# Sorting tokens to experts: four column multiplies by immediate numbers in place of one multiply by a table, on GpSimd

## The chip, the cores and the metric

The kernel runs on one core of one Trainium2 chip. A time is the device time of one execution in microseconds (us), and a kernel's time is the median of its executions. The profile comes from one execution, and its span is the stretch from the first to the last instruction that the profiler recorded. PE is TensorE, PEld its weight load, DVE is VectorE, ACT is ScalarE, POOL is GpSimd, SP is SyncE.

## The reference, cut to what matters

The model is four gated layers, each an attention and a feed-forward part, over x of shape (4, 1024, 256). The change lies in the third feed-forward part, a mixture of 16 experts where each of the 4096 tokens goes to its two best experts:

```
logits = (xt @ Wr + br) / TEMP
probs = jax.nn.softmax(logits, axis=-1)
w, idx = jax.lax.top_k(probs, TOP_K)
w = w / jnp.clip(jnp.sum(w, axis=-1, keepdims=True), 1e-09)
comb = comb.at[jnp.arange(T)[:, None], idx].add(w)
h = jax.nn.gelu(jnp.einsum('td,edh->teh', xt, W1) + b1, approximate=False)
o = jnp.einsum('teh,eho->teo', h, W2) + b2
y = xt + jnp.einsum('teo,te->to', o, comb)
```

The kernel does not compute all 16 experts for all tokens. It sorts the 8192 pairs of token and expert by expert into 79 tiles of 128 slots, and runs each tile through the weights of its one expert.

## The kernel before, in words

The function `stage_l2_ffn` has these steps in order. First all 32 tiles of 128 tokens are normalised, and PE computes the router's logits while SP loads the weights of the 16 experts (lines 2540 and 2542) and then the second bias, spread over 128 partitions (line 2545). DVE picks the two best experts of each token and counts each pair's slot among the 79 x 128 sorted slots. `slot_j` holds the tile (0 to 78) and `slot_p` the place in the tile (0 to 127), for 64 columns of 128 pairs (KT = 64).

Then comes the sort, which this document calls the loop of groups. It inverts the map from pairs to slots by matrix products of one-hot rows, in NCH = 16 groups of GR = 4 columns:

- DVE compares `iota_j` with `slot_j` (line 2621, 4 x 79 = 316 elements): `ohj`, the one-hot of the tile. Then it compares `iota_p` with `slot_p` (line 2625, 4 x 128 = 512 elements): `ohp`, the one-hot of the place. Both inputs of both lie in SBUF.
- ACT multiplies `ohj` by the partition number into the left half of `ident` (line 2856). POOL multiplies `ohj` by the column's number plus one, taken from the table `code`, into the right half of `ident` (line 2707).
- PE multiplies `ohp` transposed by `ident`, four products of 158 columns a group, all 64 added into one bank (line 2775).

All these tiles have two buffers (u = g % 2) and lie inside `moe_w1e`, the name that the trace shows. The order is set by semaphores. DVE writes `ohj` of group g only when ACT and POOL are done with group g - 2 (`part_ready`, `code_ready`), and `ohp` of group g when PE is done with group g - 2 (`inv_ps`). POOL starts group g when `ohj_ready` says so and PE is done with group g - 2. PE needs `ohp_ready`, `part_ready` and `code_ready` of its own group.

After the loop DVE copies the sums out (line 2639) and makes the row and token numbers (lines 2641 to 2644). POOL then starts the gathers of tokens (line 2715), and the 79 tiles run through the experts (lines 2791, 2803, 2813 on PE).

The line with the operands that the change touches:

```
nc.gpsimd.tensor_tensor(ident[:, u, :, ET:2 * ET], ohj[:, u, :, :], code[:, at].unsqueeze(2).to_broadcast((P, GR, ET)),
                        ALU.mult).then_inc(s.code_ready, 1)
```

Before the loop POOL writes its tables once: line 2686 to 2699, with `code` at line 2693. `IOTAS` is the count of `iota_ready` that DVE, ACT and PE wait for.

Three other places with GpSimd work serve as rows below: line 612 (a multiply with a spread operand, like line 2707), line 2070 (the same kind, on POOL and on DVE), and lines 854 and 2200 (copies, one operand from SBUF).

Of the kernel before, what the change touches and what calls it, by code (L numbers as in the profile page):

```python
# [8 lines left out]
BF16 = mybir.dt.bfloat16  # L9
# [3 lines left out]
ALU = mybir.AluOpType  # L13
# [3 lines left out]
P = 128  # L17
# [79 lines left out]
def scope(nc, name):  # L97


    ctx = ExitStack()  # L100
    g = Names(ctx=ctx)
    sems = []

    def end():
        if sems:
            nc.clear_and_free_semaphores(sems)
            nc.all_engine_barrier()

    def sem(n):
        sems.append(nc.alloc_semaphore(name=f"{name}_{n}"))  # L110
        return sems[-1]

    ctx.callback(end)
    g.sb = lambda n, shape, dt=F32: ctx.enter_context(nc.sbuf_tensor(f"{name}_{n}", shape, dt))
    g.ps = lambda n, shape, dt=F32: ctx.enter_context(nc.psum_tensor(f"{name}_{n}", shape, dt))
    g.sem = sem
    return g
# [1870 lines left out]
def unrolled(n, parts):  # L1988


    lead = max(x for _, x in parts)
    for s in range(-lead, n):
        for part, x in parts:
            if 0 <= s + x < n:
                part(s + x, (s + x) % 2)
# [448 lines left out]
ET = (B * S * TOP - EXPERTS) // P + EXPERTS  # L2444
# [3 lines left out]
def stage_l2_ffn(nc, io, sh):  # L2448
# [10 lines left out]
    s = scope(nc, "moe")  # L2459
    HC = HID // P  # L2460
    KT = TOP * T
    RES = TOP * B * S
    NX, XN, GR, QT = 4, 16, 4, 4
    NCH = KT // GR
    with s.ctx:
# [21 lines left out]
        ohj = half[:, 2 * GR * P:2 * GR * P + 2 * GR * ET].rearrange("p (u n j) -> p u n j", u=2, n=GR)  # L2487
        ident = half[:, 2 * GR * (P + ET):2 * GR * (P + 3 * ET)].rearrange("p (u n j) -> p u n j", u=2, n=GR)
# [3 lines left out]
        tgw = s.sb("tgw", [P, TOP, T])  # L2492
        keep, keep_b = s.sb("keep", [P, T]), s.sb("keep_b", [P, T])
        iota_e, pcol = s.sb("iota_e", [P, EXPERTS]), s.sb("pcol", [P, 1])
        iota_p, iota_j, code = s.sb("iota_p", [P, P], BF16), s.sb("iota_j", [P, ET], BF16), s.sb("code", [P, KT], BF16)
        tri, onesb = s.sb("tri", [P, P], BF16), s.sb("onesb", [P, P], BF16)
        n_own, e_col = s.sb("n_own", [P, EXPERTS], BF16), s.sb("e_col", [P, 1], BF16)
        tiles_i = s.sb("tiles_i", [P, EXPERTS], I32)
        tiles, begin, base, begun = (s.sb(n, [P, EXPERTS]) for n in ("tiles", "begin", "base", "begun"))
# [17 lines left out]
        results_loaded = [[s.sem(f"results_loaded{k}_{q}") for q in range(T // QT)] for k in range(TOP)]  # L2517
        y_stored = (s.y_stored0, s.y_stored1)
        tg = sh.gates[:, 6:7]
        IOTAS = 8  # L2520

        def xn(t):
            k = t % XN
# [2 lines left out]
        def gathered(t):  # L2526
            return xin[:, (t % NX) * D:(t % NX + 1) * D]

        with nc.Block() as block:
            @block.sync  # L2530
            def _(sp):
                sp.dma_start(wr[:, :, :], weight_view(io.L2_ffn_Wr)).then_inc(s.small_loaded, 16)
                sp.dma_start(br[:, :], io.L2_ffn_br.unsqueeze(1)).then_inc(s.small_loaded, 16)
                sp.dma_start(b1[:, :], io.L2_ffn_b1_cols).then_inc(s.w_loaded, 16)
                for e in range(EXPERTS):
                    if e == EXPERTS - 2:
                        sp.wait_ge(s.lgt_ps, T // QT)
                    if e == EXPERTS - 1:
                        sp.wait_ge(s.lg_ps, T // QT)
                    sp.dma_start(w1[:, e * DC * HID:(e + 1) * DC * HID].rearrange("p (c n) -> p c n", c=DC),  # L2540
                                 weight_view(io.L2_ffn_W1[e])).then_inc(s.w_loaded, 16)
                    sp.dma_start(w2[:, e * HC * D:(e + 1) * HC * D].rearrange("p (c n) -> p c n", c=HC),
                                 weight_view(io.L2_ffn_W2[e])).then_inc(s.w_loaded, 16)
                sp.wait_ge(s.ranked, 1)
                sp.dma_start(b2r[:, :], io.L2_ffn_b2.rearrange("e d -> (e d)").partition_broadcast(P)).then_inc(s.b2_loaded, 16)

                sp.wait_ge(s.w1e_ready, ET)
                sp.wait_ge(s.y_stored0, 16 * ((ET + 1) // 2))
                sp.wait_ge(s.y_stored1, 16 * (ET // 2))
                for q in range(T // QT):  # L2550
                    for k in range(TOP):
                        at = (k * T + q * QT) * P
                        sp.dma_start(results[:, k, q * QT:(q + 1) * QT, :],
                                     ys[at:at + QT * P, :].rearrange("(t p) d -> p t d", p=P)).then_inc(results_loaded[k][q], 16)

            @block.vector
            def _(dve):
# [26 lines left out]
                c.link(nc.vector.tensor_copy(idx[:, :].rearrange("p (k t) -> p k t", k=TOP), i8[:, :, 0:TOP].rearrange("p t k -> p k t")))  # L2584
                dve.wait_ge(s.iota_ready, IOTAS)
                c.link(nc.vector.tensor_tensor(oh, idx[:, :].rearrange("p (k t) -> p k t", k=TOP).unsqueeze(2).to_broadcast((P, TOP, EXPERTS, T)),
# [96 lines left out]
            @block.gpsimd  # L2683
            def _(pool):
                c = Chain(pool, s.iota_ready)
                c.link(nc.gpsimd.memset(resets, 1.0))
                nc.gpsimd.memset(resets.rearrange("p (e t) -> p e t", e=EXPERTS)[:, :, 0], 0.0).then_inc(s.iota_ready, 1)
                nc.gpsimd.iota(iota_e[:, :], [[1, EXPERTS]], base=0, channel_multiplier=0, allow_small_or_imprecise_dtypes=True)
                nc.gpsimd.iota(pcol[:, :], [[0, 1]], base=0, channel_multiplier=1, allow_small_or_imprecise_dtypes=True).then_inc(s.iota_ready, 1)
                nc.gpsimd.iota(iota_p[:, :], [[1, P]], base=0, channel_multiplier=0, allow_small_or_imprecise_dtypes=True)  # L2690
                nc.gpsimd.iota(iota_j[:, :], [[1, ET]], base=0, channel_multiplier=0,
                               allow_small_or_imprecise_dtypes=True).then_inc(s.iota_ready, 1)
                nc.gpsimd.iota(code[:, :], [[1, KT]], base=1, channel_multiplier=0,
                               allow_small_or_imprecise_dtypes=True).then_inc(s.iota_ready, 1)
                nc.gpsimd.iota(spare[:, :], [[P, ET]], base=RES + P, channel_multiplier=1,
                               allow_small_or_imprecise_dtypes=True).then_inc(s.iota_ready, 1)
                c.n = 6
                c.link(nc.gpsimd.memset(onesb[:, :], 1.0))
                c.link(nc.gpsimd.affine_select(out=tri[:, :], in_=onesb[:, :], compare_op=ALU.is_gt, fill=0.0, base=0, pattern=[[1, P]],
                                               channel_multiplier=-1))  # L2700

                for g in range(NCH):
                    u, at = g % 2, slice(g * GR, (g + 1) * GR)
                    pool.wait_ge(s.ohj_ready, g + 1)
                    if g >= 2:
                        pool.wait_ge(s.inv_ps, g - 1)
                    nc.gpsimd.tensor_tensor(ident[:, u, :, ET:2 * ET], ohj[:, u, :, :], code[:, at].unsqueeze(2).to_broadcast((P, GR, ET)),
                                            ALU.mult).then_inc(s.code_ready, 1)

                pool.wait_ge(s.rows_ready, 1)  # L2710

                def gather(t, u):
                    if t >= NX:
                        pool.wait_ge(s.et_ps, t - NX + 1)
                    nc.gpsimd.indirect_dma_start(out=gathered(t), out_offset=None, in_=xnd,  # L2715
                                                 in_offset=bass.IndirectOffsetOnAxis(ap=token[:, t:t + 1], axis=0)).then_inc(xs_loaded[t % NX], 16)

                def store(t, u):
                    pool.wait_ge(s.y_ready, t + 1)
                    nc.gpsimd.indirect_dma_start(out=ys, out_offset=bass.IndirectOffsetOnAxis(ap=row[:, t:t + 1], axis=0),  # L2720
                                                 in_=y[:, u, :], in_offset=None).then_inc(y_stored[u], 16)

                unrolled(ET, [(gather, NX), (store, 0)])
                pool.wait_ge(s.y_stored0, 16 * ((ET + 1) // 2))
                pool.wait_ge(s.y_stored1, 16 * (ET // 2))
                pool.wait_ge(s.kept, T)
                for t in range(T):
                    pool.wait_ge(s.scaled, t + 1)
                    nc.gpsimd.tensor_tensor(x_tile(sh, t), x_tile(sh, t), results[:, 0, t, :], ALU.add).then_inc(s.summed, 1)

            @block.tensor
            def _(pe):
# [30 lines left out]
                unrolled(T // QT, [(front, 2), (logits, 1), (back, 0)])  # L2763
                pe.wait_ge(s.iota_ready, IOTAS)
                pe.wait_ge(s.own_ready, 1)
# [54 lines left out]
            def _(act):  # L2820
# [28 lines left out]

                act.wait_ge(s.iota_ready, IOTAS)  # L2850
                for g in range(NCH):
# [172 lines left out]
```

## Time and profile before

| what | value |
|---|---|
| median of 3 runs | 1966.88 us (1962.58 to 1968.02) |
| the profiled execution's own time | 1966.81 us |
| its span | 1964.8 us |
| busy: PE, PEld, DVE | 84%, 64%, 58% |
| busy: ACT, POOL | 45%, 16% |
| mean granted TensorE clock | 0.929 of full |

The shares are averages over eight stages with different limits. The loop of groups lies between 1123.7 and 1149.7 us of the span, and what happens there is read from the views of that stretch.

### The profile page before, as it was taken

What the parts mean: (1) busy time and instruction counts of PE and PEld (TensorE: products, weight loads), DVE (VectorE), ACT (ScalarE), POOL (GpSimd) and SP (SyncE); (2) the same over time, 40 slices, a digit from 0 to 9 for tenths busy, and PEclk for the clock granted to TensorE, in tenths of its full rate; (3) what the DMA queues carried; (4) which work ended last, traced back from release to release, by engine and by line L of the source; (5) the groups of instructions that cost most, each with busy time, mean ns of one, the idle gap of its engine ahead of it and who ended that gap; (6) DMA issues with size and microseconds to landing.
All of it is one profiled execution on the core that took longest, in us unless ns stands there. A gap on an engine that the chain in (4) does not pass through costs nothing. (4 is left out here: it accounts for less than half of the span.)

```text
span 1964.8 us, 29987 instructions
## 1 busy us (share of the span) xinstructions
PE 1655.1 (84%) x10149; PEld 1254.3 (64%) x10149; DVE 1147.5 (58%) x2495; ACT 888.6 (45%) x1803; POOL 321.5 (16%) x359
## 2 busy tenths in 40 slices
PE   7894688896689996899997669999954999969998
PEld 5452245555566675688886359999953888854446
DVE  4664567775435646888887753322237889841115
ACT  2233567664432220255664345555543666523213
POOL 0000000000000000411110055555553111101110
PEclk9897799998879998999999779999986999979999
DMA  5001000002000000100000932222243000010002
GB/s 152 1 1 44 0 0 1 1 1 91 25 1 1 1 1 9 29 1 2 2 1 3 376 127 73 71 71 71 73 150 87 2 1 2 1 46 1 1 0 86
DMA packets 64428, 78.77 MB, mean 40 GB/s; under 512 B 14763, under 2 KB 54239, under 8 KB 63903
## 3 DMA queue, kind: packets, MB, share of 16 engines
q1 hardware_dynamic: 46599, 49.19, 7.6%
q0 software_dynamic: 7584, 20.72, 3.3%
q10 hardware_dynamic: 10104, 7.01, 1.2%
q8 instruction: 84, 1.38, 0.3%
q14 instruction: 57, 0.47, 0.1%
HBM read 58.16 MB, written 18.74 MB: 39 GB/s over the span
## 5 line engine op out<-in xcount | busy, mean ns | idle before, releaser
L2803 PEld LDWEIGHTS moe_bank<-moe_xt,moe_w1e 128*128 128x128 f32 x1264 | 154.8, 193 | 5.7 <-DVE moe_xt L2651 1.7
L2803 PE MATMUL moe_bank<-moe_xt,moe_w1e 128*128 128x128 f32 x1264 | 155.4, 277 | 1.1 <-DVE moe_xt L2651 1.1
L2813 PE MATMUL moe_bank<-moe_w,moe_xin 128*128 x632 | 149.3, 379 | 0.0
L2877 ACT ACTIVATE moe_xin<-moe_bank,moe_b 128x128 f32<-128x128 f32 x316 | 90.4, 368 | 125.1 <-PE moe_bank L2803 125.1
L376 PE MATMUL l0f_hb<-l0f_xt,l0f_w 128*128 128x512 f32 x256 | 125.9, 624 | 5.4 <-DVE l0f_a L307 3.8
L1078 POOL TENSOR_TENSOR all_x<-all_x,l1f_bias 128x256 f32 x32 | 23.1, 724 | 649.9 <-DVE l1f_xn L190 649.9
L2813 PEld LDWEIGHTS moe_bank<-moe_w,moe_xin 128*128 128x128 f32 x632 | 114.0, 190 | 12.3
L195 DVE BATCH_NORM_STATS2 all_stats<-all_x 128x6 f32<-128x256 f32 (+1 forms) x256 | 104.0, 421 | 8.4
L2660 DVE TENSOR_TENSOR moe_y<-moe_bank,moe_b2r 128x256 f32<-128x256 f32 x79 | 33.5, 425 | 118.7 <-PE moe_bank L2813 118.7
L2720 POOL DMA_INDIRECT moe_results<-moe_y,moe_row x79 | 78.0, 987 | 124.7 <-DVE moe_y L2660 121.5
L2651 DVE COPY moe_xt<-moe_bank 128x256 f32<-128x256 f32 x79 | 33.6, 425 | 106.2 <-PE moe_bank L2791 106.2
L1892 PE MATMUL l3f_bank<-l3f_xt,l3f_wx 128*128 128x512 f32 x192 | 87.0, 604 | 0.0
L1967 ACT ACTIVATE l3f_gate<-l3f_bank,l3f_bg 128x512 f32<-128x512 f32 x48 | 32.9, 687 | 115.1 <-PE l3f_bank L1900 105.4
L2868 ACT ACTIVATE moe_w1e<-moe_w 128x1024 f32 x79 | 83.4, 1057 | 2.7 <-issue 1.7
L2327 PE MATMUL l2x_o_bank<-l2x_vrow,l2x_pt 128*128 128x136 f32 (+1 forms) x640 | 81.3, 282 | 0.0
L2715 POOL DMA_INDIRECT moe_xin<-moe_inputs,moe_token x79 | 76.8, 972 | 26.3 <-PE moe_bank L2791 21.6
L2327 PE MATMUL l3x_o_bank<-l3x_vrow,l3x_pt 128*128 128x136 f32 (+1 forms) x640 | 81.0, 282 | 0.0
L376 PEld LDWEIGHTS l0f_hb<-l0f_xt,l0f_w 128*128 128x128 f32 x256 | 46.9, 200 | 48.7 <-issue 47.7
L2327 PEld LDWEIGHTS l2x_o_bank<-l2x_vrow,l2x_pt 128*128 128x128 f32 (+1 forms) x640 | 77.3, 192 | 0.4
L2327 PEld LDWEIGHTS l3x_o_bank<-l3x_vrow,l3x_pt 128*128 128x128 f32 (+1 forms) x640 | 77.1, 191 | 0.4
L305 DVE SCALAR_TENSOR_TENSOR l0f_a<-l0f_hb,l0f_cw,l0f_a 128x1023 f32<-128x1023 f32 x32 | 41.0, 1282 | 61.5 <-ACT l0f_a L487 61.5
L1816 DVE TENSOR_TENSOR l3f_prod<-l3f_gate,l3f_ct 128x512 f32<-128x512 f32 x12 | 8.3, 692 | 95.0 <-ACT l3f_gate L1967 95.0
(473 smaller groups left out, 3802.3 us busy)
## 6 DMA issues: line engine op xcount, KB each, us to landing
moe_w<-in_L_ffn_W SPq DMA_DIRECT2D x32, 512.0 KB
moe_w<-moe_results SPq DMA_DIRECT2D x16, 512.0 KB, 8.8
all_x<-in_x SPq DMA_DIRECT2D x4, 1024.0 KB, 14.0
out_x<-all_x SPq DMA_DIRECT2D x8, 512.0 KB, 2.9
l0f_w<-in_L_ffn_w_T SPq DMA_DIRECT2D x2, 1024.0 KB
moe_inputs<-moe_xin ACTq DMA_DIRECT2D x8, 256.0 KB, 7.6
moe_inputs<-moe_w1e ACTq DMA_DIRECT2D x8, 256.0 KB, 7.9
moe_b2r<-in_L_ffn_b SPq DMA_DIRECT2D x1, 2048.0 KB, 13.8
```

The costliest lines, as they stand in the source:

```text
L195: return nc.vector.bn_stats(sh.stats[:, ds(t * 6, 6)], x_tile(sh, t))
L305: k.link(nc.vector.scalar_tensor_tensor(a[:, u, 1:S], h[:, 0:S - 1], cw[:, m, 0:1], a[:, u, 1:S], ALU.mult, ALU.add))
L376: ins = nc.tensor.matmul(hb[g % 2][:, half * 512:(half + 1) * 512], w1[:, d, m * P:(m + 1) * P], xt[:, b % 2, d, half * 512:(half + 1) * 5 ...
L1892: ins = nc.tensor.matmul(bank[3 * m + k][:, :], wx[:, k, c, m * P:(m + 1) * P], xt[:, c, b * S + j * G:b * S + (j + 1) * G], start=(c == 0 ...
L2327: ins = nc.tensor.matmul(o_bank[:, m * VW:(m + 1) * VW], pt[0:rows(i), u, n, j * P:(j + 1) * P], vrow[0:rows(i), ds((t // TB) * (DC * NV * ...
L2651: nc.vector.tensor_copy(xt[:, u, :], bank[3 * u][:, 0:D]).then_inc(s.et_ready, 1)
L2715: nc.gpsimd.indirect_dma_start(out=gathered(t), out_offset=None, in_=xnd, in_offset=bass.IndirectOffsetOnAxis(ap=token[:, t:t + 1], axis=0 ...
L2720: nc.gpsimd.indirect_dma_start(out=ys, out_offset=bass.IndirectOffsetOnAxis(ap=row[:, t:t + 1], axis=0), in_=y[:, u, :], in_offset=None).t ...
L2803: ins = nc.tensor.matmul(out, w1e[:, at:at + P], xt[:, u, c * P:(c + 1) * P], start=(c == 0), stop=(c == DC - 1))
L2813: ins = nc.tensor.matmul(bank[4 + u][:, 0:D], ht[:, u, c * P:(c + 1) * P], w2[:, ds(e * (HC * D) + c * D, D)], start=(c == 0), stop=(c == ...
L2868: nc.scalar.activation(w1e[:, u * DC * HID:(u + 1) * DC * HID], w1[:, ds(e * (DC * HID), DC * HID)], ACT.Copy).then_inc(s.w1e_ready, 1)
L2877: ins = nc.scalar.activation(ht[:, u, m * P:(m + 1) * P], bank[1 + u][:, m * P:(m + 1) * P], ACT.Gelu, bias=b1[:, ds(e * HC + m, 1)])
```

## The change

The table `code` goes, with the instruction that filled it and its count in `iota_ready`. In the loop, POOL's one multiply of 316 elements by a spread table becomes four multiplies of 79 elements, one a column, each with the column's number as an immediate. The semaphore `code_ready` is raised by the fourth.

```diff
-        iota_p, iota_j, code = s.sb("iota_p", [P, P], BF16), s.sb("iota_j", [P, ET], BF16), s.sb("code", [P, KT], BF16)
+        iota_p, iota_j = s.sb("iota_p", [P, P], BF16), s.sb("iota_j", [P, ET], BF16)
...
-        IOTAS = 8
+        IOTAS = 7
...
-                nc.gpsimd.iota(code[:, :], [[1, KT]], base=1, channel_multiplier=0,
-                               allow_small_or_imprecise_dtypes=True).then_inc(s.iota_ready, 1)
...
-                c.n = 6
+                c.n = 5
...
                 for g in range(NCH):
-                    u, at = g % 2, slice(g * GR, (g + 1) * GR)
+                    u = g % 2
                     pool.wait_ge(s.ohj_ready, g + 1)
                     if g >= 2:
                         pool.wait_ge(s.inv_ps, g - 1)
-                    nc.gpsimd.tensor_tensor(ident[:, u, :, ET:2 * ET], ohj[:, u, :, :], code[:, at].unsqueeze(2).to_broadcast((P, GR, ET)),
-                                            ALU.mult).then_inc(s.code_ready, 1)
+                    for n in range(GR):
+                        ins = nc.gpsimd.tensor_scalar(ident[:, u, n, ET:2 * ET], ohj[:, u, n, :], float(g * GR + n + 1), None, ALU.mult)
+                    ins.then_inc(s.code_ready, 1)
```

## Rows read from the trace of the kernel before

**Rows 1.** The page: the span, and each engine's busy time.
```profile
span 1964.8 us, 29987 instructions
...
PE 1655.1 (84%) x10149; PEld 1254.3 (64%) x10149; DVE 1147.5 (58%) x2495; ACT 888.6 (45%) x1803; POOL 321.5 (16%) x359
```

**Rows 2.** Busy time by stretch (start:end us, length, engines, PEclk, DMA, GB/s): the loop.
```profile
1123.70:1149.70 26.00, 11.02 (x65) 6.53 (x65) 24.45 (x37) 10.43 (x18) 17.41 (x16) 0.50 0.73 263
```

**Rows 3.** Who waited for whom, 1120 to 1160 us (total us, times, longest).
```profile
PE moe_bank L2775 <- POOL moe_w1e L2707: 21.6, 16, 8.5
...
DVE moe_found L2639 <- PE moe_bank L2775: 1.4, 1, 1.4
```

**Rows 4.** Timeline of all engines, mid-loop (start us, length us, engine, line, operation).
```profile
1138.51 0.68 DVE L2625 TENSOR_TENSOR moe_w1e<-moe_iota_p,moe_slot_p 128x512 bf16<-128x512 bf16 x1
1138.63 0.57 ACT L2856 ACTIVATE moe_w1e<-moe_w1e,moe_pcol 128x316 bf16<-128x316 bf16 x1 [0.95 <-DVE moe_w1e L2621]
1138.67 1.09 POOL L2707 TENSOR_TENSOR moe_w1e<-moe_w1e,moe_code 128x316 bf16<-128x316 bf16 x1 [0.42 <-DVE moe_w1e L2621]
1139.12 0.99 DVE L2621 TENSOR_TENSOR moe_w1e<-moe_iota_j,moe_slot_j 128x316 bf16<-128x316 bf16 x1
...
1139.91 0.69 PE L2775 MATMUL moe_bank<-moe_w1e 128*128 128x158 bf16 x4 [0.83 <-POOL moe_w1e L2707]
1140.03 0.68 DVE L2625 TENSOR_TENSOR moe_w1e<-moe_iota_p,moe_slot_p 128x512 bf16<-128x512 bf16 x1
```

**Rows 5.** Timeline of DVE, the first two groups.
```profile
1123.73 0.49 DVE L2621 TENSOR_TENSOR moe_w1e<-moe_iota_j,moe_slot_j 128x316 bf16<-128x316 bf16 x1 [0.21 <-DVE moe_slot_j L2612]
1124.14 0.68 DVE L2625 TENSOR_TENSOR moe_w1e<-moe_iota_p,moe_slot_p 128x512 bf16<-128x512 bf16 x1
1124.74 1.00 DVE L2621 TENSOR_TENSOR moe_w1e<-moe_iota_j,moe_slot_j 128x316 bf16<-128x316 bf16 x1
```

**Rows 6.** Line 2707's instructions (ns min/median/max, first and last start us).
```profile
L2707 POOL TENSOR_TENSOR moe_w1e<-moe_w1e,moe_code x16: 1017/1092/1095, 1124.4 to 1147.8; 128x316 bf16<-128x316 bf16 x16
```

**Rows 7.** Timeline of POOL: one copy in another stage.
```profile
1501.25 0.45 POOL L2200 COPY l3x_vrow<-l3x_ones_row 128x320 f32<-128x320 f32 x1 [12.73 <-DMA l3x_ones_row<-in_head_rows]
```

**Rows 8.** Line 2070's instructions, on POOL and on DVE.
```profile
L2070 POOL TENSOR_TENSOR l2x_kbd<-l2x_kt,l2x_hm x6: 1218/1221/1227, 858.7 to 988.9; 128x616 f32<-128x616 f32 x6
...
L2070 DVE TENSOR_TENSOR l2x_kbd<-l2x_kt,l2x_hm x2: 794/796/799, 832.1 to 832.8; 128x616 f32<-128x616 f32 x2
L2070 DVE TENSOR_TENSOR l3x_kbd<-l3x_kt,l3x_hm x2: 787/869/951, 1501.4 to 1502.3; 128x616 f32<-128x616 f32 x2
```

**Rows 9.** Timeline of POOL: three copies in a row, and the tables ahead of the loop.
```profile
48.10 1.75 POOL L854 COPY l0x_rhs<-l0x_crest 128x512 f32<-128x512 f32 x3
...
1079.20 0.18 POOL L2693 IOTA moe_code<- 128x64 bf16 x1
...
1079.76 0.33 POOL L2699 TENSOR_SCALAR_AFFINE_SELECT moe_tri<-moe_onesb 128x128 bf16<-128x128 bf16 x1
```

**Rows 10.** Busy time by stretch again (columns as in Rows 2).
```profile
1139.00:1142.00 3.00, 1.34 (x9) 0.80 (x8) 3.00 (x5) 1.10 (x3) 2.15 (x3) 0.50 0.73 311
1142.00:1145.00 3.00, 1.34 (x9) 0.80 (x8) 3.00 (x5) 1.10 (x3) 2.15 (x3) 0.50 0.03 11
```

**Rows 11.** The instructions of lines 612, 2200 and 854, on POOL.
```profile
L612 POOL TENSOR_TENSOR l0x_p<-l0x_p,l0x_ri x8: 703/704/731, 46.8 to 147.2; 128x308 f32<-128x308 f32 x8
...
L2200 POOL COPY l2x_vrow<-l2x_ones_row x1: 451/451/451, 831.5 to 831.5; 128x320 f32<-128x320 f32 x1
...
L854 POOL COPY l0x_rhs<-l0x_crest x4: 607/608/635, 39.5 to 49.2; 128x512 f32<-128x512 f32 x4
```

**Rows 12.** Timeline of all engines, the end of the loop.
```profile
1147.77 1.09 POOL L2707 TENSOR_TENSOR moe_w1e<-moe_w1e,moe_code 128x316 bf16<-128x316 bf16 x1 [0.42 <-DVE moe_w1e L2621]
...
1149.73 0.32 DVE L2639 COPY moe_found<-moe_bank 128x158 f32<-128x158 f32 x1 [1.44 <-PE moe_bank L2775]
...
1151.41 1.17 POOL L2715 DMA_INDIRECT moe_xin<-moe_inputs,moe_token  x1 [2.55 <-DVE moe_token L2644]
```

## The prediction

> **What bounds the kernel now.** The page first: PE is busy for 84% of the span, POOL for 16% [rows 1]. These are averages over eight stages, so the stage of the change has to be read alone. The stretch of the loop of groups is 26.0 us long; there DVE is busy 24.45 us, POOL 17.41, PE 11.02 and ACT 10.43, and PE's granted clock is 0.50, the lower of its two levels (1.2 of 2.4 GHz) [rows 2]. So DVE and POOL are the ones to look at. The waits say that PE stood for 21.6 us, in 16 waits, for line 2707 on POOL, and that what follows the loop waited for PE [rows 3]. The loop is on the path: nothing of the 79 expert tiles can start before its end, and all 26 us of it count.
>
> The timeline shows what one group is made of [rows 4]. `ohp` starts at 1138.51 and again at 1140.03: 1.52 us a group. In that, `ohp` ends at 1139.19. POOL's multiply, which started at 1138.67, ends at 1139.76, 0.57 after it. The next `ohj` started at 1139.12, but ends at 1140.11, 0.35 after POOL. So the three stand in a row: `ohp` 0.60 (from the end of `ohj` before it, 1138.59 by the same period), POOL 0.57, `ohj` 0.35, sum 1.52. They are not ordered so by any semaphore; an instruction is held until the one ahead of it on the other engine has ended. The first group shows the price without that: its `ohj` took 0.49 us, the second, begun while POOL was at work, 1.00 [rows 5]. POOL's median is 1.092 us [rows 6], where by the price below 316 elements alone would take 0.72.
>
> **Does one operand free it from this?** The trace has an answer. A POOL copy, with one operand from SBUF, ran from 1501.25 to 1501.70 [rows 7]. A DVE multiply of two SBUF operands began at 1501.4 and took 951 ns, where the same form with POOL idle took 796 [rows 8]: it ended about 0.65 after the copy's end, so it was held until then. One operand on POOL's side held DVE just as two do. I take it that the four new instructions and DVE's two comparisons still exclude each other.
>
> **The change part by part.** *Removed ahead of the loop*: the table's instruction, 0.18 us at 1079.20 [rows 9], and POOL's next work is the first group at 1124.4 [rows 6]. Nothing waits for it; nought. The weights' transfers move 311 GB/s from 1139 to 1142 and 11 GB/s after [rows 10]; they neither bound the loop nor would they hold a loop that ended 7 us earlier. The 48 added instructions have no other work behind them on POOL's queue but the gathers, which wait for the loop's result anyway.
>
> *POOL's price.* Reading instructions on POOL fit a constant plus a slope. A spread multiply takes 704 ns for 308 elements and 1221 for 616 [rows 8, 11]: 1.68 ns an element and 187 constant. A copy takes 451 for 320 and 607 for 512 [rows 11]: 0.81 ns an element and 191 constant. So one operand halves the slope, and the constant is the same. One multiply of 316 is 187 + 531 = 718 ns. A multiply by an immediate is not in this trace. Its nearest rows are the copy, and the masking select with one operand, 0.33 us for 128 columns [rows 9], that is 1.1 ns an element. For 79 columns these give 255 and 278 ns. In a row they overlap a little: three copies took 1.75 us [rows 9], so (1.75 - 0.61)/2 = 0.57 each against 0.607. So 0.22 us a column is the price in a row by the copy, 0.24 by the select. Four columns by the copy are 0.88 us, where the one multiply had 0.72: 237 ns of slope saved a group, about 0.45 us of constants added.
>
> The Trainium skill (GPSIMD Engine Reference, Performance pitfalls for Q7 kernels) says that each small read command costs some 102 cycles that do not overlap with the one before, and at its 1.2 GHz that is an estimated 0.085 us. By it a column in a row would be 0.15 us, not 0.22, and the forecast below would fall by some 2 us, to nearly no change. No run here shows such a command alone; the rows of the copies speak for more.
>
> *What of it lies on the path.* Today the constant of POOL's multiply is hidden: it starts 0.08 us after `ohj` and stands behind `ohp` meanwhile, so that only 0.57 counts [rows 4], which is its 0.53 of elements and 0.04. Of the four new ones, each that already stands behind a DVE comparison costs 0.04 + 79 x 0.81 = 0.10 us; each that follows another on POOL costs 0.22. Between two POOL instructions DVE's waiting comparison gets in, I expect, so two of the four are of the first kind and two of the second: 0.64 us, for 0.57. Then there is a new wait. `ohj` of group g + 2 needs `code_ready` of group g, which today comes long before; now POOL is one to two columns behind DVE, and DVE, with `ohp` queued behind that wait, starts about 0.08 us after the signal (the step from the end of `ohj` to POOL's start [rows 4]). Group: 0.60 + 0.35 + 0.64 + 0.08 = 1.67 us for 1.52. With 15 intervals, 15 x 0.15 = 2.3 us. At the end, POOL's last multiply starts at 1147.77 and ends 1.09 later [rows 12]; now after the last `ohj` come `ohp` with 0.60, one column of 0.10 and three of 0.22, 1.36 us for 1.17 (0.08 + 1.09). That is 0.2, and up to a column more when POOL lags: 0.3.
>
> Sum: +2.6 us. The profiled execution has 1966.81 us (its span 1964.8 [rows 1] and 2.0 around it), 0.07 under the median; on the median **1969.5 us**. Bounds: all four columns hidden, 0.42 us, without the new wait, gives 1.37 a group and -2.2 us. All four in full by the select's price, 0.96, and the wait give 1.99 and +7 us.
>
> After the loop nothing changes in length: PE's work starts from the row numbers as before, and the gathers are POOL's own [rows 12].
>
> **The rivals.**
>
> *No exclusion for one operand (faster).* Then DVE would run at its own step: 0.41 and 0.60 between starts, as in the first group [rows 5], 1.01 a group; POOL's 0.88 + 0.08, ACT's 0.57 and PE's 0.69 [rows 4] fit under it. 15 x -0.51 = -7.6 us, 1959.2. For it: it is the one thing that a second operand could have cost. Against: the copy that held DVE [rows 7, 8].
>
> *Every column pays its constant in full, and a DVE comparison gets in between (slower).* The place is POOL's queue inside one group. If the immediate's multiply costs the select's 0.278 us or more and its constant isn't hidden behind DVE's stream, four are 1.1 us on the path; with 0.95 of DVE and the wait of 0.08, 2.14 us a group, 15 x 0.62 = +9, 1976. It decides from a group of 1.9 us on (15 x 0.39 = 5.9), that is, from four columns of 0.22 us of which none is hidden. For it: no row has a POOL multiply by an immediate, and the select costs more than the copy. Against: POOL's constant is seen hidden today.
>
> *The columns keep the pair of engines in their old order* (the four run as one block, DVE behind them): one column of 0.10 and three of 0.22, 0.76 for 0.57, no new wait, +2.9 us and the tail, 1970. It is within the forecast's range and tells only the mechanism apart.
>
> **How the numbers follow.** This kernel's runs lie within 0.28% of each other, so 0.3%, 5.9 us, is about what a measurement can tell from no change. The forecast, with its bounds (1964.7 to 1972.7 for the part within 0.3%), has 0.67, the block included. The slower rival has 0.25, since it needs only a dearer instruction. The faster has 0.08, for it has a row against it. The range goes from 1963.5, the bound of hidden columns with a little of the spread of runs, to 1976, the slower rival's time; outside lie the faster rival and the far end of the slower.
>
> **What would show it.** In the profile after, line 2707's place has 64 POOL instructions of some 0.25 us where nothing holds them. `ohp`'s starts should lie 1.6 to 1.75 us apart, and the loop's stretch should grow from 26.0 to some 28.5 us. `ohj` should no longer take 0.99 in each group but 0.5 to 0.7, and DVE should have idle time ahead of it that is put down to POOL. PE should still wait for POOL. I am wrong on the exclusion if `ohj` stands at 0.49 while POOL is at work and the period is near 1.0; on the price if the columns take over 0.3 with DVE idle; and on the place if the loop's stretch and the total differ by more than the spread of the runs.

## The result, and the profile after

The changed kernel takes 1975.63 us, the median of 6 runs (1969.84 to 1976.76), the kernel before 1967.45 in its 6 runs beside them. The ratio is 1.0039, with an interval of 1.0022 to 1.0056: some 7.7 us slower. In a second comparison (the last run below) it was 1.0048, 1.0027 to 1.0069. The profiled execution has 1975.64 us, 8.8 over the profiled one of before.

The stretch from the first comparison to the first gather holds the difference. Busy time by stretch, of the kernel before and of the changed one (start:end us, length, then PE, PEld, DVE, ACT, POOL, PEclk, DMA, GB/s):

```profile
1123.73:1151.41 27.68, 11.02 (x65) 6.53 (x65) 25.70 (x42) 11.29 (x19) 17.41 (x17) 0.50 0.68 247
```

```profile
1122.88:1159.65 36.77, 11.03 (x65) 6.50 (x65) 21.77 (x42) 11.29 (x19) 31.12 (x65) 0.50 0.52 188
```

It is 9.1 us longer, with PE and ACT as busy as before and the same granted clock of 0.50. POOL's busy time rose by 13.7 us and DVE's fell by 3.9. The first comparison started 0.85 us earlier in this execution, and what follows the loop is 0.75 us longer, so the rest of the kernel differs little.

The new line 2706 in the changed kernel's view of one line (ns min/median/max, first and last start):

```profile
L2706 POOL TENSOR_SCALAR moe_w1e<-moe_w1e x64: 414/420/796, 1123.5 to 1156.7; 128x79 bf16<-128x79 bf16 x64
its engine sat idle before it (us, times) until:
  DVE moe_w1e L2621: 44.2, 1
who waited for it (us, times):
  PE moe_bank L2774: 30.7, 16
  DVE moe_w1e L2621: 8.4, 14
```

A column takes 0.42 us, and never less. The one multiply of four columns had a median of 1.092 [rows 6], held by DVE in it. POOL waited for `ohj` once, before the first group, and never again: from then on it works without a pause, and DVE and PE wait for it. DVE's 8.4 us in 14 waits is the wait on `code_ready` that was new. PE's wait rose from 21.6 us [rows 3] to 30.7.

Two groups of the changed kernel, by the timelines of POOL and of DVE (start us, length us); the first from the early part of the loop, the second from the late part:

```profile
1125.91 0.42 POOL L2706 TENSOR_SCALAR moe_w1e<-moe_w1e 128x79 bf16<-128x79 bf16 x1
1126.40 0.42 POOL L2706 TENSOR_SCALAR moe_w1e<-moe_w1e 128x79 bf16<-128x79 bf16 x1
1126.88 0.80 POOL L2706 TENSOR_SCALAR moe_w1e<-moe_w1e 128x79 bf16<-128x79 bf16 x1
1127.74 0.42 POOL L2706 TENSOR_SCALAR moe_w1e<-moe_w1e 128x79 bf16<-128x79 bf16 x1
...
1142.05 0.42 POOL L2706 TENSOR_SCALAR moe_w1e<-moe_w1e 128x79 bf16<-128x79 bf16 x1
1142.44 0.52 POOL L2706 TENSOR_SCALAR moe_w1e<-moe_w1e 128x79 bf16<-128x79 bf16 x1
1142.93 0.42 POOL L2706 TENSOR_SCALAR moe_w1e<-moe_w1e 128x79 bf16<-128x79 bf16 x1
1143.41 0.59 POOL L2706 TENSOR_SCALAR moe_w1e<-moe_w1e 128x79 bf16<-128x79 bf16 x1
...
1125.94 0.56 DVE L2621 TENSOR_TENSOR moe_w1e<-moe_iota_j,moe_slot_j 128x316 bf16<-128x316 bf16 x1 [0.33 <-POOL moe_w1e L2706]
1126.70 0.69 DVE L2625 TENSOR_TENSOR moe_w1e<-moe_iota_p,moe_slot_p 128x512 bf16<-128x512 bf16 x1 [0.20 <-PE moe_bank L2774]
1128.26 0.56 DVE L2621 TENSOR_TENSOR moe_w1e<-moe_iota_j,moe_slot_j 128x316 bf16<-128x316 bf16 x1 [0.86 <-POOL moe_w1e L2706]
...
1142.19 0.49 DVE L2621 TENSOR_TENSOR moe_w1e<-moe_iota_j,moe_slot_j 128x316 bf16<-128x316 bf16 x1 [0.86 <-POOL moe_w1e L2706]
1142.95 0.76 DVE L2625 TENSOR_TENSOR moe_w1e<-moe_iota_p,moe_slot_p 128x512 bf16<-128x512 bf16 x1 [0.27 <-PE moe_bank L2774]
1144.10 0.49 DVE L2621 TENSOR_TENSOR moe_w1e<-moe_iota_j,moe_slot_j 128x316 bf16<-128x316 bf16 x1 [0.38 <-POOL moe_w1e L2706]
```

These answer to [rows 4]. There POOL's multiply ended 0.57 us after `ohp`, and a group took 1.52 us. Here, early, four multiplies of 0.42, one of them held 0.38 by `ohp`, and steps of 0.06 to 0.08 between them make 2.32 us (1128.26 - 1125.94). Late, the holding is 0.10 and 0.17, most multiplies start just before the one ahead has ended, and a group takes 1.91 (1144.10 - 1142.19). In both profiles of this program, this one and that of the last run below, the groups from the third to the ninth take 2.3 us and the later ones 1.91, each counted from one start of `ohj` to the next. This step within the loop was a surprise of its own.

### The profile page after: what moved, and what is told of

Same layout as the page of the kernel before. It is cut to its first block and busy times, and to the rows that moved or that the text cites. A ratio compares the mean times of both kernels' runs of the same rounds, so it can differ in the third digit from the quotient of the medians.

```text
span 1973.8 us, 30034 instructions
## 1 busy us (share of the span) xinstructions
PE 1656.3 (84%) x10149; PEld 1254.5 (64%) x10149; DVE 1143.9 (58%) x2495; ACT 887.8 (45%) x1803; POOL 335.7 (17%) x406
## 5 line engine op out<-in xcount | busy, mean ns | idle before, releaser
L1900 PE MATMUL l3f_bank<-l3f_ct,l3f_wc 128*128 128x512 f32 x144 | 63.8, 592 | 0.0
```

What stands on the lines that cost most here:

```text
L1900: ins = nc.tensor.matmul(bank[3 * m + k][:, :], wc[:, k, c, m * P:(m + 1) * P], ct[:, b % 2, c, j * G:(j + 1) * G], start=False, stop=(c = ...
```

## The experiments

Periods below are the mean of the 15 steps from the first to the last `ohj` of the run's timeline of DVE; by that measure the kernel before has 1.53 us (1123.73 to 1146.70) and the changed one 2.05 (1122.88 to 1153.65). The loop is the stretch from the first `ohj` to the first gather.

### What the instructions cost by themselves

```diff
+ for _ in range(3):
+     for n in range(GR):
+         ins = nc.gpsimd.tensor_scalar(four[:, n, :], one, 3.0, None, ALU.mult)
+     cp.link(ins)
...
+ for _ in range(3):
+     cp.link(nc.gpsimd.tensor_scalar(four[:, :, :], one.unsqueeze(1).to_broadcast((P, GR, ET)), 3.0, None, ALU.mult))
...
```

> The changed kernel with POOL instructions added ahead of the loop of groups, where POOL idles for 44 us: multiplies by an immediate of 79, 158 and 316 columns, copies and two-operand multiplies of 79 columns, a multiply by an immediate in float32 and one by a number from memory. Theory A (the immediate's multiply has a dearer constant, and the copy's slope of 0.81 ns an element): 79, 158 and 316 columns take 0.42, 0.48 and 0.61 us. Theory B (it has the common constant of 0.19 and a dearer slope, 2.9 ns): 0.42, 0.65 and 1.11 us. Theory C (the price is not the instruction's, but of the loop, where DVE holds it): 0.25, 0.32 and 0.45 us. Under all, the copy of 79 takes 0.25 and the two-operand multiply 0.32. The time of the kernel stays that of the changed one, within 2 us.

The view of each added line, in order: the immediate on 79, 158 and 316 columns; the copy; two operands; the immediate in float32; the number from memory.

```profile
L2706 POOL TENSOR_SCALAR moe_found<-moe_onesb x12: 417/486/678, 1076.3 to 1081.9; 128x79 bf16<-128x79 bf16 x12
...
L2710 POOL TENSOR_SCALAR moe_found<-moe_onesb x6: 613/614/676, 1082.6 to 1085.8; 128x158 bf16<-128x158 bf16 x6
...
L2713 POOL TENSOR_SCALAR moe_found<-moe_onesb x3: 999/1002/1003, 1086.5 to 1088.7; 128x316 bf16<-128x316 bf16 x3
...
L2716 POOL COPY moe_found<-moe_onesb x12: 252/256/389, 1089.8 to 1092.7; 128x79 bf16<-128x79 bf16 x12
...
L2720 POOL TENSOR_TENSOR moe_found<-moe_onesb,moe_iota_p x12: 332/376/511, 1093.0 to 1096.9; 128x79 bf16<-128x79 bf16 x12
...
L2724 POOL TENSOR_SCALAR moe_found<-moe_spare x6: 418/425/677, 1097.4 to 1099.7; 128x79 f32<-128x79 f32 x6
...
L2728 POOL TENSOR_SCALAR moe_found<-moe_onesb,moe_pcol x12: 493/494/497, 1100.5 to 1105.9; 128x79 bf16<-128x79 bf16 x12
```

DVE's own work holds some of these, so the least counts. The immediate takes 417, 613 and 999 ns: (999 - 613)/158 = 2.44 and (613 - 417)/79 = 2.48 ns an element, with 222 ns constant. Theory B, the slope, is nearest, and A and C are out: 0.48 and 0.32 for 158 columns are not 0.61. An element by an immediate costs 3.0 times a copy's, and 1.5 times the 1.68 ns of a multiply with a spread second operand. A number from memory makes it dearer still, float32 changes nothing. The copy (0.25) and the two operands (0.33) are as reckoned from the kernel before. The Trainium skill (GPSIMD Engine Reference, Engine selection) calls an operation with one input roughly line-rate on GpSimd. No one rate for one input fits these runs: the multiply's 2.46 ns is three times the copy's 0.81. The kernel's one execution took 1972.91 us, with its loop as in the changed one.

### The split alone, one operand alone

The first of these two is the kernel before with its multiply cut in four:

```diff
- nc.gpsimd.tensor_tensor(ident[:, u, :, ET:2 * ET], ohj[:, u, :, :], code[:, at].unsqueeze(2).to_broadcast((P, GR, ET)),
-                         ALU.mult).then_inc(s.code_ready, 1)
+ for n in range(GR):
+     ins = nc.gpsimd.tensor_tensor(ident[:, u, n, ET:2 * ET], ohj[:, u, n, :],
+                                   code[:, g * GR + n:g * GR + n + 1].to_broadcast((P, ET)), ALU.mult)
+ ins.then_inc(s.code_ready, 1)
```

> The kernel before with the split alone: four two-operand multiplies of 79 columns by the table, none by an immediate. Under A or B, each takes 0.19 + 79 x 1.68 ns = 0.32 us where nothing holds it, four 1.28 in a row, and a group takes 1.6 to 1.8 us for 1.52: the kernel is 2 to 5 us slower than before. Under C (any four instructions fare so) a group takes 1.9 to 2.3 us, and the kernel is as slow as the changed one, 8 us over before.

The view of its line:

```profile
L2708 POOL TENSOR_TENSOR moe_w1e<-moe_w1e,moe_code x64: 309/316/764, 1121.2 to 1149.3; 128x79 bf16<-128x79 bf16 x64
its engine sat idle before it (us, times) until:
  DVE moe_w1e L2621: 44.3, 1
```

In the kernel before, the same view of line 2707 has for this wait:

```profile
  DVE moe_w1e L2621: 51.4, 16
```

Two groups of the split's timeline:

```profile
1132.45 0.52 DVE L2621 TENSOR_TENSOR moe_w1e<-moe_iota_j,moe_slot_j 128x316 bf16<-128x316 bf16 x1 [0.28 <-POOL moe_w1e L2708]
...
1134.24 0.52 DVE L2621 TENSOR_TENSOR moe_w1e<-moe_iota_j,moe_slot_j 128x316 bf16<-128x316 bf16 x1 [0.28 <-POOL moe_w1e L2708]
```

It took 1970.91 us, a ratio of 1.0026 (1.0012 to 1.0041): 5 us slower than before. A group takes 1.75 us on average, 1.79 (1134.24 - 1132.45) once it is steady, and the loop is 31.54 us, 3.9 longer than before and 5.2 shorter than the changed kernel's. The split alone turns POOL from an engine that waits for each group (16 waits before) into one that waits only before the first. It accounts for 3.9 of the loop's 9.1 us.

The second is the changed kernel with one multiply by an immediate:

```diff
- for n in range(GR):
-     ins = nc.gpsimd.tensor_scalar(ident[:, u, n, ET:2 * ET], ohj[:, u, n, :], float(g * GR + n + 1), None, ALU.mult)
- ins.then_inc(s.code_ready, 1)
+ nc.gpsimd.tensor_scalar(ident[:, u, :, ET:2 * ET], ohj[:, u, :, :], float(g * GR + 1), None, ALU.mult).then_inc(s.code_ready, 1)
...
```

The cut part is three lines of DVE behind the loop, which take the rows from the slots' order: the columns' own numbers are left out.

> The changed kernel with one multiply of 316 columns by one immediate a group, so one operand and no split. The columns' own numbers are left out, and rows and tokens are taken from the slots' own order instead, with as many instructions and as many rows moved. Under A it takes 0.61 us alone, 0.43 of it not hidden behind DVE, and a group 0.60 + 0.43 + 0.35 = 1.38 for 1.52: 2 us faster than before. Under B 1.11 alone, a group 1.85 or so, 5 us slower than before. Under C 0.45 alone, a group 1.25, 4 us faster. If one operand is not held by DVE at all, 1.05 to 1.1 a group and 6 to 7 us faster, under A and C.

Its timelines of POOL and of DVE, one group:

```profile
1132.56 1.17 POOL L2705 TENSOR_SCALAR moe_w1e<-moe_w1e 128x316 bf16<-128x316 bf16 x1
...
1132.79 0.72 DVE L2621 TENSOR_TENSOR moe_w1e<-moe_iota_j,moe_slot_j 128x316 bf16<-128x316 bf16 x1
1133.44 0.68 DVE L2625 TENSOR_TENSOR moe_w1e<-moe_iota_p,moe_slot_p 128x512 bf16<-128x512 bf16 x1
1134.04 0.72 DVE L2621 TENSOR_TENSOR moe_w1e<-moe_iota_j,moe_slot_j 128x316 bf16<-128x316 bf16 x1
```

This was a miss. The instruction costs 1.00 us alone, as in B, yet a group takes 1.25 (1134.04 - 1132.79), not 1.85, and the loop is 23.95 us, 3.7 shorter than before. The time is 1962.77 us; the ratio, 0.9984 (0.9967 to 1.0000), doesn't quite clear no change. The reason shows in the rows. `ohj` begins during POOL's multiply and ends at 1133.51, before the multiply does at 1133.73. It is held 0.23 us over its free 0.49, not until POOL's end. In the kernel before it was held 0.50 [rows 4, 5], until POOL's end. So this multiply with one operand holds DVE for a shorter time than the one with two, although the instruction itself is longer. What sets the group here is POOL: 1.17 and a start of 0.08 later are 1.25.

### Four copies, at the price that the forecast took

The same as the run with one immediate, with DVE's three lines behind the loop changed as there, and these lines in place of the multiply:

```diff
+ for n in range(GR):
+     ins = nc.gpsimd.tensor_copy(ident[:, u, n, ET:2 * ET], ohj[:, u, n, :])
+ ins.then_inc(s.code_ready, 1)
```

> Four copies of 79 columns a group in place of the four multiplies, so the columns' numbers are left out; rows and tokens come from the slots' order as in the run with one immediate. This gives the split the price that the forecast took for it: 0.25 us a copy, 0.20 in a row. If the forecast's reckoning was right but for the price, a group takes 0.95 + 2 x 0.10 + 2 x 0.20 + 0.08 = 1.63 us for 1.52, and the kernel is 2 us slower than before. If POOL's chain sets the group, as it does with two-operand columns (4 x 0.27 in a row and 0.7 of holding make 1.79), it is 4 x 0.2 + 0.3 to 0.7 = 1.1 to 1.5, and the kernel is 0 to 6 us faster than before.

The view of its line:

```profile
L2706 POOL COPY moe_w1e<-moe_w1e x64: 249/253/708, 1121.6 to 1145.3; 128x79 bf16<-128x79 bf16 x64
its engine sat idle before it (us, times) until:
  DVE moe_w1e L2621: 44.9, 1
```

The first and the last `ohj` of its loop:

```profile
1120.93 0.49 DVE L2621 TENSOR_TENSOR moe_w1e<-moe_iota_j,moe_slot_j 128x316 bf16<-128x316 bf16 x1 [0.21 <-DVE moe_slot_j L2612]
...
1143.29 0.53 DVE L2621 TENSOR_TENSOR moe_w1e<-moe_iota_j,moe_slot_j 128x316 bf16<-128x316 bf16 x1
```

A group takes 1.49 us on average ((1143.29 - 1120.93)/15), 1.46 and 1.6 by turns, the loop 27.19 for 27.68, and the kernel 1964.87 us: a ratio of 0.9999 (0.9989 to 1.0010). At 0.25 us a column, then, the change would have been free. The forecast's own reckoning, 1.63 for this run, comes out too high, and POOL's chain, 1.1 to 1.5, holds at its upper end. From here to the changed kernel the loop grows by 9.6 us. A copy lacks two things of the multiply, its price and its changing number, and the run with one number, below, parts them: 6.5 us (33.68 - 27.19) go with the dearer instruction, 3.1 with the numbers.

### The step inside the loop

Four runs ask why the early groups take 2.32 us and the late ones 1.91. In the changed kernel the weights' transfers end at the same time as the early part, near 1142 us. So DVE's first group was put behind the last transfer:

```diff
  for k in range(XN // 2):
      dve.wait_ge(xn_stored[k], 16 * (T // XN))
+ dve.wait_ge(s.b2_loaded, 16)
```

> The changed kernel, with DVE waiting for the second bias to land before the first group, so that no transfer runs beside the loop. In the changed kernel a group takes 2.32 us while transfers run and 1.91 after they end, with a step of 0.06 us between POOL's instructions in the first part and of -0.03 in the second. Theory D (the transfers cost POOL 0.09 us at each instruction): 1.91 a group from the second group on, and 16 groups in some 31 us. Rival E (POOL and DVE fall into one of two rhythms by the order of their starts): 2.32 a group at first here too. The kernel as a whole is some 15 us slower than the changed one under D and 19 under E, because of the wait.

DVE's timeline, at three places of its loop:

```profile
1150.52 0.56 DVE L2622 TENSOR_TENSOR moe_w1e<-moe_iota_j,moe_slot_j 128x316 bf16<-128x316 bf16 x1 [0.87 <-POOL moe_w1e L2707]
1152.84 0.56 DVE L2622 TENSOR_TENSOR moe_w1e<-moe_iota_j,moe_slot_j 128x316 bf16<-128x316 bf16 x1 [0.72 <-POOL moe_w1e L2707]
...
1162.13 0.49 DVE L2622 TENSOR_TENSOR moe_w1e<-moe_iota_j,moe_slot_j 128x316 bf16<-128x316 bf16 x1 [0.86 <-POOL moe_w1e L2707]
1164.04 0.49 DVE L2622 TENSOR_TENSOR moe_w1e<-moe_iota_j,moe_slot_j 128x316 bf16<-128x316 bf16 x1 [0.38 <-POOL moe_w1e L2707]
```

No transfer runs from 1142 to 1160 us, and the groups still take 2.32 at first, then 1.91 from the same group on, in a loop of 36.76 us for 36.77. Its one execution took 1994.02 us. The transfers are not it: theory D falls, and the end of the transfers at that moment was chance.

Next, numbers 64 times as large:

```diff
- float(g * GR + n + 1), None, ALU.mult)
+ 64.0 * (g * GR + n + 1), None, ALU.mult)
...
- scalar_tensor_tensor(part, kt, float(P), part, ALU.mult, ALU.add)
+ scalar_tensor_tensor(part, kt, P / 64.0, part, ALU.mult, ALU.add)
```

> The changed kernel with each immediate 64 times as large (64 to 4096 in place of 1 to 64), and the later step on DVE scaled by 1/64, so the results are the same. In the changed kernel the loop's period drops from 2.32 to 1.91 us at the ninth group, whose immediates are the first over 32. If the numbers' size sets that, all groups from the second on take 1.91 and the loop is 3 us shorter. If it is the place in the loop (a rhythm of POOL and DVE), the step is at the ninth group again.

Neither came. The loop is 38.95 us, 2.2 longer, and the one execution took 1981.58 us. The short groups of 1.91 are now the fourth and fifth, and all from the sixth on take 2.3:

```profile
1129.79 0.49 DVE L2621 TENSOR_TENSOR moe_w1e<-moe_iota_j,moe_slot_j 128x316 bf16<-128x316 bf16 x1 [0.77 <-POOL moe_w1e L2706]
1131.70 0.49 DVE L2621 TENSOR_TENSOR moe_w1e<-moe_iota_j,moe_slot_j 128x316 bf16<-128x316 bf16 x1 [0.38 <-POOL moe_w1e L2706]
...
1147.55 0.57 DVE L2621 TENSOR_TENSOR moe_w1e<-moe_iota_j,moe_slot_j 128x316 bf16<-128x316 bf16 x1 [0.87 <-POOL moe_w1e L2706]
1149.87 0.56 DVE L2621 TENSOR_TENSOR moe_w1e<-moe_iota_j,moe_slot_j 128x316 bf16<-128x316 bf16 x1 [0.87 <-POOL moe_w1e L2706]
```

The instructions, their order and their waits are the same; only the numbers differ. So the numbers matter, and not by being over 32. The last pair takes the change of number away, and repeats the changed kernel beside it:

```diff
- float(g * GR + n + 1), None, ALU.mult)
+ 3.0, None, ALU.mult)
...
```

Here too the columns' numbers are left out, and DVE's three lines behind the loop are those of the run with one immediate.

> The changed kernel with the same immediate, 3, in all 64 multiplies, so the columns' numbers are left out; rows and tokens come from the slots' order. In the changed kernel POOL's next multiply starts 0.06 us after the end of the one before in groups 1 to 7 and mostly 0.03 before it from group 8 on; with numbers 64 times as large the short steps lie at other groups. If a change of the number from one multiply to the next costs the 0.09, all steps are short here, 1.91 us a group throughout, 16 groups in some 31 us, 4 us over before. If the steps are a rhythm of the waits, some groups take 2.32 here too.

> The changed kernel itself, beside the kernel before on the same chip as the run with one number. Its ratio to before should be 1.004 again. The step from 2.32 to 1.91 us a group lies at the ninth group again if the program alone sets it, and elsewhere if it differs between executions.

Busy time by stretch of the loop of the run with one number, and of DVE's timeline two groups:

```profile
1122.33:1156.01 33.68, 11.03 (x65) 6.52 (x65) 21.75 (x42) 11.30 (x19) 30.46 (x65) 0.50 0.57 205
```

```profile
1140.58 0.49 DVE L2621 TENSOR_TENSOR moe_w1e<-moe_iota_j,moe_slot_j 128x316 bf16<-128x316 bf16 x1 [0.38 <-POOL moe_w1e L2706]
...
1142.49 0.49 DVE L2621 TENSOR_TENSOR moe_w1e<-moe_iota_j,moe_slot_j 128x316 bf16<-128x316 bf16 x1 [0.38 <-POOL moe_w1e L2706]
```

With one number, all steps between POOL's multiplies are short (-0.02 to -0.03 us), from the third group on all take 1.91 to 1.94 us, and the loop is 33.68 us. The changed kernel again has 36.77 and its step at the same group. So multiplies whose number changes cost 3.1 us of the loop's 9.1. The kernels as a whole stand at 1.0032 (1.0015 to 1.0050) and 1.0048 (1.0027 to 1.0069); these intervals overlap, so that the 3.1 us are shown in the loop and not by the totals. Which changes of a number cost it, and why others don't, stays open.

### A version that is faster than both

Two of the four columns go to ACT, which has time, and POOL keeps two, in one multiply by the table:

```diff
- nc.gpsimd.tensor_tensor(ident[:, u, :, ET:2 * ET], ohj[:, u, :, :], code[:, at].unsqueeze(2).to_broadcast((P, GR, ET)),
-                         ALU.mult).then_inc(s.code_ready, 1)
+ two = slice(g * GR, g * GR + 2)
+ nc.gpsimd.tensor_tensor(ident[:, u, 0:2, ET:2 * ET], ohj[:, u, 0:2, :], code[:, two].unsqueeze(2).to_broadcast((P, 2, ET)),
+                         ALU.mult).then_inc(s.code_ready, 1)
...
- nc.scalar.activation(ident[:, u, :, 0:ET], ohj[:, u, :, :], ACT.Copy, scale=pcol[:, 0:1]).then_inc(s.part_ready, 1)
+ nc.scalar.activation(ident[:, u, :, 0:ET], ohj[:, u, :, :], ACT.Copy, scale=pcol[:, 0:1])
+ for n in range(2, GR):
+     ins = nc.scalar.activation(ident[:, u, n, ET:2 * ET], ohj[:, u, n, :], ACT.Copy, scale=float(g * GR + n + 1))
+ ins.then_inc(s.part_ready, 1)
```

> The kernel before with two of the four columns moved to ACT, as two of its own multiplies by an immediate, and two left to POOL in one two-operand multiply of 158 columns by the table. By the rows of before POOL's takes 0.19 + 158 x 1.68 ns = 0.45 us, of which 0.04 + 0.27 stands between DVE's comparisons: 0.60 + 0.31 + 0.35 = 1.26 us a group for 1.52, 4 us faster than before. ACT then has 0.57 and two more, 1.1 us if one costs 0.25. If one costs over 0.35, ACT sets the group at 1.3 or more and the gain is under 3 us.

The timelines of POOL and of all engines, one group:

```profile
1136.99 0.83 POOL L2708 TENSOR_TENSOR moe_w1e<-moe_w1e,moe_code 128x158 bf16<-128x158 bf16 x1 [0.42 <-DVE moe_w1e L2621]
...
1137.41 0.41 ACT L2859 ACTIVATE moe_w1e<-moe_w1e 128x79 bf16<-128x79 bf16 x2
1137.43 0.73 DVE L2621 TENSOR_TENSOR moe_w1e<-moe_iota_j,moe_slot_j 128x316 bf16<-128x316 bf16 x1
...
1138.69 0.73 DVE L2621 TENSOR_TENSOR moe_w1e<-moe_iota_j,moe_slot_j 128x316 bf16<-128x316 bf16 x1
```

A group takes 1.26 us (1138.69 - 1137.43), as reckoned, and the loop is 23.47 us. The kernel takes 1959.93 us: a ratio to before of 0.9972 (0.9962 to 0.9981), 5.5 us faster. ACT's two columns take 0.41 together; POOL waits for `ohj` again in each group, so that its constant is hidden.

## Why the prediction was right and wrong

The sign was right, and the time lies in the range, at its upper end: 1975.63 for 1969.5, in 1963.5 to 1976. But the likeliest case, a difference of less than 0.3%, did not come: by the two comparisons it is 0.39% and 0.48%, though both intervals reach a little below 0.3%. The slower rival came, which had a chance of 0.25 and gave 1976. Its condition, a multiply by an immediate that costs the select's 0.278 us or more, was met and passed. That its time is so near is luck in part. It added four columns of 0.28 us, 0.95 of DVE and 0.08 to a group of 2.14; the runs show columns of 0.42 us and 0.27 to 0.38 of DVE's holding, 2.05 on average. Two errors cancel.

**The term that failed is the price of a column.** "Its nearest rows are the copy, and the masking select with one operand": these gave 0.255 and 0.278 us alone. It is 0.42, because the slope is 2.46 ns an element where 0.81 to 1.1 was taken; the constant, 0.22 for 0.19, was nearly right. The sign that the prediction named for a wrong price came: the column at 1127.74 takes 0.42 us while DVE stands idle. With copies in their place, at the price that was taken, the kernel is as fast as before (0.9999). So "one operand halves the slope" was true of a copy and false of this multiply, and the saving in slope never existed. (The prediction's 237 ns for it is a slip: its own slopes give 316 x (1.68 - 0.81) = 275. It does not enter the sum.) The step from one column to the next was mis-sized too: taken from the copies as an overlap of some 0.04 us, it is a pause of 0.06 to 0.08 in the early groups.

**Which columns are hidden** was not right either. Two of four were to stand behind DVE's comparisons, for 0.64 us a group. Put the measured price into that reckoning and a group takes 0.95 + 2 x 0.23 + 2 x 0.39 + 0.08 = 2.27 us; 2.05 was measured, and with the copies 1.49 for 1.63. What sets a group is a sum along POOL alone: four columns (1.68), the steps between (0.27 early, -0.02 late), and how long DVE holds them (0.38 early, 0.27 late), which makes 2.33 and 1.93 where 2.32 and 1.91 were measured. No case of the prediction had POOL alone as the bound; the slower rival, whose place is POOL's queue, still added DVE's 0.95.

**The new wait** on `code_ready` is there, as said, but with 0.33 to 0.87 us of DVE's time a group in place of 0.08. It is not a price of its own: DVE waits because POOL is late.

**The exclusion** was half right. DVE and POOL hold each other with one operand too: `ohp` held a column for 0.38 us, and one multiply of 316 columns held `ohj` for 0.23. But "one operand on POOL's side held DVE just as two do" was read from a single copy, and for this multiply it falls: `ohj` ended 0.22 us before POOL did. The faster rival had its grain there; with one multiply a group the loop was in fact 3.7 us shorter.

**Command by command.** The rule of the Trainium skill (GPSIMD Engine Reference, Performance pitfalls for Q7 kernels) was taken to put a column in a row at an estimated 0.15 us, 0.07 below the rows of the copies. Here the copies stepped by 0.20 us a column, nearer to the rows' 0.22, and the multiplies by 0.39, where both are too low.

**What was hidden** stayed so: no run shows a gain from the table's instruction, and the transfers neither bound the loop nor, by the run behind them, slowed it. The loop was to grow to 28.5 us in the measure of the prediction, from 26.0 by 2.6; it grew by 9.1. Of these, the split costs 3.9 (two-operand columns), the dearer multiply 2.1 more (33.68 - 31.54, by the run with one number), and the changing numbers 3.1. The shares hold for this order of steps: cut into copies, the split by itself costs nothing.

## What to carry to other kernels

Price an instruction by its own operation and not by the number of its operands: on POOL a multiply by an immediate cost three times a copy for each element, and more than a multiply of two tensors. When one instruction is cut into several, first look whether its engine waits for its input in each round (16 waits here): that wait hid a constant for nothing. Here the cut used it up, and with columns of 0.32 or 0.42 us POOL became the bound. Where an engine and the one that feeds it hold each other, look for a third with idle time; half the columns on ACT gave 5.5 us.

## What the runs showed of the hardware that was not expected

The multiply by an immediate takes 222 ns and 2.46 ns an element on POOL, in bfloat16 as in float32 (417 and 418 ns for 79 columns); by a number from memory 493 ns. While it ran, a two-operand DVE instruction was let in and ended 0.22 us before it; beside a two-operand multiply on POOL the same instruction ended 0.35 us after it [rows 4]. And the step from one multiply to the next hangs on the numbers: with one number in all 64 each starts 0.03 us before the end of the one ahead, with changing numbers often 0.06 to 0.08 us after it. Copies and two-operand multiplies in the same place step evenly, starting 0.05 and 0.04 us before the end of the one ahead, but for one of the copies. By which rule the numbers do it was not found.
